# Ten embedding fields by one-hot matmul in place of eight, with shared buffers for the first dense layer

**Profiler page.** The page is one execution under the profiler, slowest core; times in us unless marked ns, Lnnn a source line. Parts: engine busy times, 40 slices in busy tenths (PEclk is TensorE's granted clock), DMA queues, the critical chain, the costliest instruction groups (busy, mean ns, idle before and its releaser), DMA issues.

```text
span 803.5 us, 16758 instructions
## 1 busy us (share of the span) xinstructions
PE 691.7 (86%) x5568; PEld 586.9 (73%) x5568; DVE 638.0 (79%) x1061; ACT 540.7 (67%) x1163; POOL 516.4 (64%) x488
## 2 busy tenths in 40 slices
PE   1305856999899998999899998999899999999897
PEld 1304645888788886888688887888688878888786
DVE  4619779798978999698978899798978897888800
ACT  3014756776867787577867786777767786788742
POOL 6777777777777777777777777777777781000000
PEclk9999978999999999999999999999999999999999
DMA  7289979577859787596959696687949695864000
GB/s 179 47 135 242 168 206 134 127 136 175 131 135 161 161 157 161 117 146 140 141 126 152 148 169 150 144 146 154 146 115 156 136 154 118 156 142 132 1 5 1
DMA packets 209048, 109.46 MB, mean 136 GB/s; under 512 B 175596, under 2 KB 185001, under 8 KB 208886
## 3 DMA queue, kind: packets, MB, share of 16 engines
q1 hardware_dynamic: 193170, 104.52, 62.8%
q0 software_dynamic: 15488, 4.00, 7.3%
q10 hardware_dynamic: 356, 0.52, 0.3%
HBM read 99.00 MB, written 9.97 MB: 136 GB/s over the span
## 4 chain that ended last, share of the span: by engine, by line
PE 49%; POOL 15%; DVE 14%; issue 11%; ACT 5%; DMA 3%; SPq 1%; DVEq 0%; ACTq 0%; POOLq 0%
POOL emb L418 15%; PE acc L786 11%; DVE lo L607 7%; PE px L739 7%; PE px L740 6%; PE mid L767 6%; PE px L741 6%; PE acc L803 3%; DVE onehot L575 3%; PE acc L814 3%; ACT hi L432 2%; DVE ring L602 2%; PE mid L749 2%; PE px L734 2%; PE mid L754 1%
## 5 line engine op out<-in xcount | busy, mean ns | idle before, releaser
L418 POOL DMA_INDIRECT emb<-in_tbl,idx x484 | 516.2, 1067 | 150.2 <-issue 146.1
L432 ACT ACTIVATE hi<-ring 128x512 fp32r<-128x512 f32 x384 | 232.0, 605 | 144.7 <-DVE ring L602 79.7
L607 DVE TENSOR_TENSOR lo<-ring,hi 128x512 fp32r<-128x512 f32 x384 | 262.4, 683 | 64.1 <-ACT hi L432 63.2
L602 DVE TENSOR_TENSOR ring<-ops 128x512 f32<-128x512 f32 x384 | 269.2, 701 | 43.8 <-DMA ops<-eT 25.9
L739 PE MATMUL px<-hi,w0h 128*128 128x512 f32 x384 | 164.2, 428 | 2.3 <-DVE lo L607 2.3
L786 PE MATMUL acc<-gram,w1T 128*128 128x128 f32 x1248 | 158.4, 278 | 0.0
L786 PEld LDWEIGHTS acc<-gram,w1T 128*128 128x128 f32 x1248 | 149.5, 191 | 11.2 <-issue 7.7
L740 PE MATMUL px<-hi,w0l 128*128 128x512 f32 x384 | 157.0, 409 | 0.0
L741 PE MATMUL px<-lo,w0h 128*128 128x512 f32 x384 | 155.4, 405 | 0.0
L432 ACT ACTIVATE gram<-mid 128x960 f32<-128x960 f32 (+1 forms) x128 | 83.4, 711 | 43.0 <-PE mid L767 43.0
L767 PE MATMUL mid<-diag,xT 64*128 64x160 f32 x1024 | 88.1, 311 | 26.2 <-ACT diag L505 20.7
(11 more groups left out here) (67 smaller groups left out, 604.8 us busy)
## 6 DMA issues: line engine op xcount, KB each, us to landing
ops<-eT SPq DMA_DIRECT2D x465, 156.0 KB
emb<-in_tbl,idx POOLq DMA_INDIRECT x484, 5.8
ops<-eT SPq DMA_DIRECT2D x155, 44.0 KB
eT<-emb SPq DMA_DIRECT2D x14, 312.0 KB
eT<-emb SPq DMA_DIRECT2D x14, 296.0 KB
idb<-in_idsT SPq DMA_DIRECT2D x16, 256.0 KB
w1T<-in_W1T SPq DMA_DIRECT2D x1, 2496.0 KB
ops<-eT SPq DMA_DIRECT2D x24, 78.0 KB
```

The lines of the kernel that those rows point to most:

```text
L418: pool.indirect_dma_start(out=emb[:, n, f, :], out_offset=None, in_=tables[f], in_offset=bass.IndirectOffsetOnAxis(ap=idx[:, n, f:f + 1], ...
L432: return act.activation(dst, src, ACT.Copy)
L602: dve.tensor_tensor(ring[c % RING][:, :], ops[:, b, n, columns(k)], ops[:, b, m, columns(k)], ALU.mult).then_inc(product, 1)
L607: dve.tensor_tensor(lo[:, c, :], ring[c % RING][:, :], hi[:, c, :].bitcast(F32), ALU.subtract).then_inc(lo_ready, 1)
```

**Timings so far.**

| what | value |
|---|---|
| median of three runs | 806.45 us |
| profiled execution: its own time / span in the trace | 805.3 us / 803.5 us |
| TensorE matmul busy | 691.7 us (86%) |
| VectorE busy | 638.0 us (79%) |
| ScalarE busy | 540.7 us (67%) |
| GpSimd busy (484 gathers) | 516.4 us (64%) |
| gathers, line 418: idle before them, "issue" | 146.1 us |
| chain that ended last: TensorE / GpSimd / VectorE | 49% / 15% / 14% |
| mean granted clock of TensorE | 0.972 of full speed |

**Computes.**

```python
e = jnp.stack([tbl_f[ids[:, f]] for f in range(39)], axis=1)        # 2048 x 39 x 16
x = e
for W in (W0, W1):                                                  # 128 rows each
    inter = (x[:, :, None, :] * e[:, None, :, :]).reshape(B, last * F, D)
    x = jnp.einsum('bid,hi->bhd', inter, W)
    outs.append(x.sum(axis=-1))
h = jnp.concatenate([z, dense_ctx], axis=1)                         # 2048 x 272
h = jnp.maximum(h @ W_top1 + b_top1, 0.0)                           # 512
h = jnp.maximum(h @ W_top2 + b_top2, 0.0)                           # 256
y = h @ W_top3
```

**Modification.**

`LOOK` goes from 8 to 10: from the third tile on, ten fields come from one-hot matmuls and 29 from gathers, in place of 8 and 31. The first two tiles have groups of ten and four in place of eight and six. `o0h`, `o0l`, `z1h`, `z1l` become views of the second halves of `h1h` and `h1l`, and `dense` becomes a row block of `h2`. The copy into `o0h` of a pair's first tile moves from period 5 to period 7 and waits for the second dense layer of the pair before; the load of `dense` waits for the third.

```diff
-LOOK, SMALLS = 8, 14
+LOOK, SMALLS = 10, 14
-OUT0_AT, Z1_AT = (5, 9), (8, 11)
+OUT0_AT, Z1_AT = (7, 9), (8, 11)
         denseT = sb("denseT", [KD, ROWS2], F32R)
-        dense = sb("dense", [KD, ROWS2])
-        o0h = sb("o0h", [P, PAIR, TB], F32R)
-        o0l = sb("o0l", [P, PAIR, TB], F32R)
-        z1h = sb("z1h", [P, PAIR, TB], F32R)
-        z1l = sb("z1l", [P, PAIR, TB], F32R)
         h1h = sb("h1h", [P, N1 // P, ROWS2], F32R)
         h1l = sb("h1l", [P, N1 // P, ROWS2], F32R)
+        o0h, o0l = (h1h[:, m, :].rearrange("p (n b) -> p n b", b=TB) for m in (2, 3))
+        z1h, z1l = (h1l[:, m, :].rearrange("p (n b) -> p n b", b=TB) for m in (2, 3))
         h2 = sb("h2", [P, N2 // P, ROWS2])
         y = h2[0:1, 0, :]
+        dense = h2[0:KD, 1, :]
...
             def load_dense(it, s):
-                wait(sp, dense_lo, count(it, 1, s))
+                wait(sp, l3_done, count(it, 1, s))
...
                         t = PAIR * s + n
-                        wait(act, l1_done, count(it, 2, 2 * s))
+                        wait(act, l2_done, count(it, 1, s))
                         wait(act, gram_kept, count(it, PB, BLOCKS * (t + 1)))
                         copy(o0h[:, n, :], gram[:, n, F, :]).then_inc(out0_hi, 1)
```

**Predicted.** TensorE was taken to set the pace from about 140 us on, GpSimd being slower only in the start. 806.5 + 5.6 (matmuls) + 2 (VectorE) - 0.6 (gathers) = 813.5 us, range 806 to 820.

**Effect.** Slower: a run takes 1.3% more time than it did.

The changed kernel takes 817.21 us (median of four, 815.32 to 818.34) against 806.84 us before (a fourth run has joined the three whose median was 806.45 us): a ratio of 1.0134, 95% interval 1.010 to 1.0169. Its profiled execution took 817.5 us with a span of 815.7 us, 12.2 us longer than the span before.

A forecast was written before the change was run, and what follows sets the result against it.

The forecast's parts named there:

- 7.6 us for matmuls and VectorE together: The two added costs in the forecast's sum: 5.6 us for TensorE's extra look-up matmuls and 2 us for TensorE's waits on VectorE.
- 16 more matmuls take 0.43 us; times 14 tiles 5.6 us: TensorE's look-up on the chain: 64 matmuls take 1.72 us, 16 more add 0.43 us per tile; 5.6 us in all.
- VectorE: 0.3 us per pair, 2 us: TensorE's waits for VectorE's squares and look-up reduction: longer comparisons were put at 0.3 us per pair, 2 us in all.
- the 120 ns of plain proportion: VectorE's eight comparisons per tile: 1024 to 1280 columns was to take each from 0.48 to about 0.60 us.
- 0 to 1 us gained there: Gathers of tiles 2 and 3 in the start: four fewer, at most 5.5 us, counted as 0 to 1 us gained.
- The shared buffers: Views in shared buffers: free a period or more before being written again, so their new waits should cost nothing.

**Why the prediction was right in its direction and range, and where its sum was off.**

The prediction was 813.5 us with 806 to 820; measured were 817.21 us against 806.84 us. Slower was right. In the sum, the term for TensorE's matmuls was too large, the one for VectorE too small, and the longer start and the clock were missing. That its 7.6 us for matmuls and VectorE together lie near the 8.0 us measured at equal clock is luck: it gave most of them to TensorE, and most are VectorE's.

Below, a pair is two tiles of 128 samples, one iteration of the loop, and a half pair is one of them.

- **The main cause is VectorE's longer comparisons for the one-hot rows, in every tile from the third on.** Ten fields are 1280 columns in place of 1024, and one comparison went from 483 to 555 ns, eight per tile. With only eight fields compared, and all else as changed, the kernel took 811.62 us (ratio to before 1.0083); with ten compared and only eight multiplied it took 817.14 us (ratio 1.015), no less than the changed kernel with its ratio of 1.0134. The runs of the two, 807.37 to 816.29 us and 814.9 to 823.05 us, overlap only at the edge. In the traces, one of each kernel, the span after the start is 643.2 to 644.8 us in the four kernels that compare eight fields and 650.0 to 651.8 us in the four that compare ten.
- **"16 more matmuls take 0.43 us; times 14 tiles 5.6 us" failed.** The duration was right (a look-up went from 1.72 to 2.12 us on the chain), its place was not. A matmul that stands on the chain adds to the end only if TensorE doesn't wait for something later in the same stretch. In one half of each pair it has such a wait, for VectorE's sum of the look-up, and the extra matmuls only shorten it: from 0.8 to 0.4 us with ten fields compared, from 0.6 to 0.3 us with eight. That half took 42.3 us with 64 matmuls and with 80; taking out the longer comparisons instead brought it from 42.29 to 41.70 us, where eight fields throughout have 41.68 us. Only in the other half do the matmuls count: they and the reduction are 0.42 us per pair with eight fields compared (0.2 to 0.3 us for the matmuls alone with ten, at the same granted clock), so at most some 2.5 us over the six pairs whose look-ups lie behind the start.
- **"VectorE: 0.3 us per pair, 2 us" was the under-sized term.** The comparisons alone are 0.92 us per pair, some 5.5 us over six pairs, although one comparison grew less than assumed (72 ns, not the 120 ns of plain proportion). VectorE's busy share of 79% over the whole span hid that there are stretches in which it is the late one: before the change it was busy for 18.95 us of the 20 us of a pair in which TensorE waits longest for its squares, and TensorE for 16.87. That wait was in the trace of before, once per pair, and it was a sign of the limit, not of a small loss. After the change there are two per pair (from 240 to 600 us 8.1 us in eight waits, against 5.9 in four). The Trainium skill, page "VectorE: DVE Perf Modes", section on the TRN2 errata, says that an operation from SBUF pays a fixed extra time per instruction; this trace agrees as far as a fixed part goes: 256 more columns cost 72 ns, so by estimate 1024 columns would be 288 ns of the 483 measured.
- **The longer start was missing from the sum.** The prediction followed the start's chain over GpSimd's gathers, counted 0 to 1 us gained there, and put the new groups of the first two tiles at nothing without a reason. In the changed kernel no gather is on the chain; the start goes through the one-hot work of the first two tiles, whose groups are now ten and four fields instead of eight and six, and through SyncE's in-order queue, where the stores of the first tile stand behind a load of ids that waits for the second tile's comparisons. These stores begin at 41.06 us, not 37.48, and the first products come 5.0 us later; the two kernels with the same start that leave out part of the later look-ups began them at 40.90 us and had their first products 2.8 and 3.5 us later than before. With the 10/4 groups in the first two tiles alone, eight fields after them, the kernel took 809.57 us, ratio 1.0043: about 3.5 us. How the split does this is not settled further: with 8/6 groups put back the kernel took 818.69 us, its tables being prepared in three pieces, which delayed its first look-up by 1.4 us; and with the load of ids moved behind the stores it took 814.15 us, an interval (1.0067 to 1.0153) that overlaps the changed kernel's. What the four gathers saved in the third and fourth tiles gave was not measured by itself.
- **The clock was not in the sum, and gave something back.** At equal clock the ten fields cost 1.34 us per pair (88.65 us against 87.31 us), 8.0 us over six pairs; in the traces the span after the start grew by only 5.5 us, and TensorE's granted clock fell in all six pairs before the change and in three of the six after it. These are one execution of each kernel; in the one with ten fields compared and eight multiplied it fell in all six again.
- **The shared buffers** were judged right: with them alone the kernel took 804.95 us against 805.79 us, ratio 1.002 with 1 inside its interval.

So the 10.4 us are some 4 to 5.6 us of comparisons (817.21 or 817.14 us against 811.62, compared by ratio or directly), about 3.5 us of the first tiles' groups, and a remainder of 1.3 to 3 us for which the matmuls, the reduction and the larger loads of ids are left. The 95% intervals of the kernels that take something out overlap at their edges, so the split between these is rough, and it takes for granted that the parts add up.

**What to carry to other kernels.**

Work moved off an engine that runs ahead gained nothing here: GpSimd ended with 58 us of new idle time in 360. Before adding work to two engines, look for the places where the one waits for the other, however short: here the added time counted on the late engine (VectorE) and was free on the other wherever such a wait came behind it. A change of group sizes also changes the first, unpipelined round, where an in-order queue can pass the delay of one chain on to another that doesn't need it.

**What the runs showed of the hardware.**

TensorE's clock fell in some pairs and not in others after the same waits. In the changed kernel it waited 1.65 us and, one group of matmuls later, 1.55 us, at 317 us and again at 407 us. The first time the 512-column matmuls that followed started 0.43 us apart, the 1.2 GHz level, and the granted clock from 310 to 330 us was 0.91; the second time they started 0.23 us apart, the 2.4 GHz level, and it was 1.00 from 400 to 420 us. Timeline of TensorE, changed kernel, after the first of them:

```profile
320.30 0.80 PE L734 MATMUL px<-sq,wsq 117*128 117x512 f32 x1 [1.55 <-DVE sq L611]
320.89 0.63 PE L739 MATMUL px<-hi,w0h 128*128 128x512 f32 x1
321.31 0.63 PE L740 MATMUL px<-hi,w0l 128*128 128x512 f32 x1
```

And after the second:

```profile
410.39 0.50 PE L734 MATMUL px<-sq,wsq 117*128 117x512 f32 x1 [1.55 <-DVE sq L611]
410.73 0.40 PE L739 MATMUL px<-hi,w0h 128*128 128x512 f32 x1
410.96 0.40 PE L740 MATMUL px<-hi,w0l 128*128 128x512 f32 x1
```

A half pair with such a fall took 47.81 to 48.95 us, without it 46.36 us, so by estimate a fall costs 1.5 to 2.6 us, more than the 1.34 us that the ten fields cost per pair. The Trainium skill, page "TensorE: Matmul & The Clock Gate", Part 1, gives the same two levels, with 512-column matmuls 426.7 and 215.7 ns apart; the trace agrees at the lower level, and its 0.23 us is a little above the figure for the upper one. Why the fall came in one pair and not in the next was not tried.

The kernel that compares eight and multiplies ten ranged from 807.37 to 816.29 us in eleven runs with the clock between 0.939 and 0.977, a wider spread than the 803.1 to 809.28 us of ten runs with eight fields and shared buffers; what sets it is open.
